# A stack of attention and feed-forward blocks on eight cores: the rotary stage's softmax division moved to GpSimd, a table load moved ahead of its waits, and four engine orders rewritten

## Chip, cores and metric

One Trainium2 chip, all eight cores, each running the same program on its own part of the data. The metric is the device time in microseconds of the slowest core. In this text PE is TensorE, DVE is VectorE, ACT is ScalarE and POOL is GpSimd, as the profile names them.

## What is computed

The reference takes x of 2 x 2048 x 128 and adds four blocks to it in turn: a dense attention, a feed-forward with blockwise FP4 rounding, a windowed transformer block and, last, a stack of six layers of local attention with rotary tables, each followed by a gated feed-forward. Only the last of these is touched. One of its layers, cut to what matters:

```
# attention half, x has tokens shifted by one in half of its features
q, k, v = split(x @ Wqkv)                      # 16 heads of 64
q = l2norm(q) * qs ; k = l2norm(k) * ksc
q = q * cos * scale + rotate_half(q) * sin * scale
k = k * cos / scale + rotate_half(k) * sin / scale
# windows of 32 queries against 64 keys (own window and the one before)
attn = softmax(8 * q k^T + mask) ; x = x + (attn v) @ Wo
# feed-forward half, again on shifted tokens
xn = layernorm(x) * g + b
a, gate = split(xn @ W1 + b1)
x = x + (a * gelu(gate)) @ W2 + b2
```

The softmax is computed as maximum, subtraction, exponential, sum, reciprocal and a multiplication by the reciprocal. That multiplication is the operation that changes its engine.

## The kernel before

Each core holds six tiles of 128 tokens with 128 features, and the function `rotary_stage` walks over **items**: a pair of layer and tile, 32 in all (six tiles in the first two layers, five in the other four). Every engine has its own instruction stream, a loop over t written out by hand in the order in which that engine works through the parts of several items at once; an iteration t of the loop handles the projections of item t, the scores of item t-1, the softmax of item t-2 (its maximum at the end of iteration t-1), the attention and output projection of item t-3 and the feed-forward of item t-4. Engines are held together by semaphores only: a part waits for counts (`wait_ge`) and is never reordered. So what an engine does is fixed by this order, and a wait in one part holds up everything behind it on that engine.

The parts, with their lines in the profile:

- PE: `x_transpose` (L1931 to L1933) brings a tile into feature order. `qk_chunk` 0 to 3 (L1942) make 512 columns each of q and k in two PSUM banks that take turns; chunk c waits until DVE has rotated chunk c-2. `v_chunks` (L1999) make v. `qk_features` 0 to 3 (L1949) transpose the normalised q and k. `scores` (L1962, L1969), `attend` (L1986, L1989), `project` (L2007), `shift_rows` (L2016 to L2019), `normed_features` (L2026), `hidden` (L2035) and `down` (L2044) follow the formulas above. The small results share two PSUM banks in a fixed turn (`turn`, `bank_read`): a writer waits for the reader of the bank's use before. So chunk 2 of the features waits for the copy of chunk 0, chunk 3 for that of chunk 1, `down` for the copy of chunk 2 and `shift_rows` for the copy of chunk 3.
- ACT: `square` (L2088) of each projection chunk, `features` (L2096, the copies of the transposed chunks), `root` (L2117, L2120), `ln_root` (L2124, L2126), `probabilities` (the exponential, L2131), `next_keys` (L2141), `o_copy` (L2136), `v_copy` (L2146), `make_band` (six copies, L2156), `gain` (L2112) and `gelu`: two waits, a table load (L2102), three gelus (L2104), and a second table load (L2106) that brings back the table of ln and exp.
- DVE: `rotate` (two products, L2217, and a sum of squares, L2220, for each of four chunks), `maximum` (L2247, L2250), `softmax` (sum L2261, reciprocal L2263, product L2265), `turn_probabilities` (a 32x32 block transpose, L2272), `attention_sum` (L2277), `gate` (L2229), `feed_sum` (L2235), `row_moments` (L2240, L2243), `norm_rows` (L2256), `x_copy` (L2207).
- POOL: `rotated_sum` (two additions for each chunk, L2320), `clamp` (L2342), `normalise_rows` (one product for each chunk, L2349), `tables` (L2312), and two of the eight band copies (L2329).

SP only issues the weights of the next layers; its stream isn't touched.

The lines that the change speaks of most, on DVE:

```
def softmax(t):
    dve.wait_ge(exped, upto(t))
    nc.vector.tensor_reduce(sm[:, :], heads(pr[:, :]), AX.X, ALU.add)
    dve.drain()
    nc.vector.reciprocal(rs[:, :], sm[:, :])
    dve.drain()
    nc.vector.tensor_tensor(out=heads(pn[:, :]), in0=heads(pr[:, :]), in1=bcast(rs[:, :], W),
                            op=ALU.mult).then_inc(scaled, 1)
```

Of the kernel before, what the change touches and what calls it, by code (L numbers as in the profile page):

```python
# [1799 lines left out]
def rotary_stage(nc, R, sets, tab, const):  # L1800
# [13 lines left out]
    with ExitStack() as ctx:  # L1814
# [38 lines left out]
        zeroed = k.sem("zeroed")  # L1853
# [69 lines left out]
        def _(pe):  # L1923
# [124 lines left out]
            for t in range(-1, n_items + 4):  # L2048
                if has(t, n_items):
                    x_transpose(t)  # L2050
                if has(t - 1, n_items):
                    qk_chunk(t - 1, 3)
                if has(t, n_items):
                    qk_chunk(t, 0)
                if has(t - 3, n_items):
                    attend(t - 3)
                if has(t, n_items):
                    qk_chunk(t, 1)
                if has(t - 4, n_items):
                    normed_features(t - 4)  # L2060
                if has(t - 3, n_items):
                    project(t - 3)
                if has(t - 4, n_items):
                    hidden(t - 4)
                if has(t - 1, n_items):
                    qk_features(t - 1, 0)
                if has(t, n_items):
                    v_chunks(t)
                if has(t - 1, n_items):
                    qk_features(t - 1, 1)  # L2070
                    qk_features(t - 1, 2)
                if has(t, n_items):
                    qk_chunk(t, 2)
                if has(t - 1, n_items):
                    qk_features(t - 1, 3)
                if has(t - 4, n_items):
                    down(t - 4)
                if has(t - 1, n_items):
                    scores(t - 1)
                if has(t - 3, n_items):  # L2080
                    shift_rows(t - 3)

        @block.scalar
        def _(act):
# [13 lines left out]
            def gelu(t):  # L2098
                wait_weights(act, 2, t)
                act.wait_ge(gate_ps, upto(t))  # L2100
                act.wait_ge(h_sb, upto(t - 1, NJ2))
                nc.scalar.preload_act_table_set("gelu_and_others")  # L2102
                for j, m in enumerate(JW2):
                    nc.scalar.activation(gl[0:m, j, :], pS[0:m, 0, j * P:(j + 1) * P], ACT.Gelu,  # L2104
                                         bias=here[t].b1g[0:m, j:j + 1]).then_inc(gate_sb, 1)
                nc.scalar.preload_act_table_set("natural_log_exp_and_others")  # L2106
# [54 lines left out]
            for t in range(-1, n_items + 4):  # L2161
                if has(t - 4, n_items):
                    gelu(t - 4)
                if has(t - 1, n_items):
                    features(t - 1, 0)
# [3 lines left out]
                if has(t - 1, n_items):  # L2169
                    features(t - 1, 1)  # L2170
                    features(t - 1, 2)
                if has(t, n_items):
                    square(t, 2)
                if has(t - 1, n_items):
                    features(t - 1, 3)
# [7 lines left out]
                if has(t - 1, n_items):  # L2183
                    probabilities(t - 1)
                    next_keys(t - 1)
                if has(t - 2, n_items):
                    o_copy(t - 2)
                if has(t, n_items):
                    root(t)
                if has(t + 1, n_items):  # L2190
                    square(t + 1, 0)
                if has(t - 3, n_items):
                    gain(t - 3)
                if has(t + 1, n_items):
                    square(t + 1, 1)

        @block.vector
        def _(dve):
# [60 lines left out]
            def softmax(t):  # L2259
                dve.wait_ge(exped, upto(t))  # L2260
                nc.vector.tensor_reduce(sm[:, :], heads(pr[:, :]), AX.X, ALU.add)  # L2261
                dve.drain()
                nc.vector.reciprocal(rs[:, :], sm[:, :])  # L2263
                dve.drain()
                nc.vector.tensor_tensor(out=heads(pn[:, :]), in0=heads(pr[:, :]), in1=bcast(rs[:, :], W),  # L2265
                                        op=ALU.mult).then_inc(scaled, 1)

            def turn_probabilities(t):
                dve.drain()
# [10 lines left out]
            for t in range(-1, n_items + 4):  # L2280
                if has(t - 1, n_items):
                    rotate(t - 1, 3)
# [11 lines left out]
                if has(t, n_items):  # L2294
                    rotate(t, 1)
                    rotate(t, 2)
                if has(t - 4, n_items):
                    feed_sum(t - 4)
                if has(t - 3, n_items):
                    row_moments(t - 3)  # L2300
                if has(t + 1, n_items):
                    x_copy(t + 1)
                if has(t - 1, n_items):
                    maximum(t - 1)

        @block.gpsimd
        def _(pool):
# [31 lines left out]
            pool.drain()  # L2339
            def clamp(t):  # L2340
# [13 lines left out]
            for t in range(n_items + 2):  # L2354
                if has(t - 1, n_items):
                    rotated_sum(t - 1, 3)
                    normalise_rows(t - 1, 0)
                    normalise_rows(t - 1, 1)
                    normalise_rows(t - 1, 2)
                    normalise_rows(t - 1, 3)  # L2360
                if has(t, n_items):
                    rotated_sum(t, 0)
                if has(t + 1, n_items):
                    tables(t + 1)
                if has(t - 2, n_items):
                    make_band(t - 2)
                if has(t, n_items):
                    rotated_sum(t, 1)
                    rotated_sum(t, 2)
                    clamp(t)  # L2370
# [121 lines left out]
```

## Time and profile before

| | us |
|---|---|
| median of 3 runs | 2049.7 (2043.55 to 2056.39) |
| the profiled execution, whole | 2055.72 |
| its span on the slowest core (core 2) | 2053.9 |
| spans of all cores | 2031.5 to 2053.9 |
| busy on core 2: PE, DVE, ACT, POOL | 1695.1, 1503.6, 1424.2, 544.4 |
| first x_copy of the rotary stage (L2207), last | 1377.9, 1970.7 |

The profiled execution is one run, 6.0 us above the median. The rotary stage takes the last third of the span, from 1377 us on. Start times in the timelines count from the span's start. Within one engine an instruction may start before the one ahead of it has ended, so the distance between two starts is what an instruction costs in a full stream, and its own duration is what somebody on another engine waits for.

### The profile page before, as it was taken

To read this page: it belongs to the slowest core of one execution; us is meant where nothing else is said; L and a number is where in the kernel's file an instruction comes from. 1 tells how busy PE (TensorE), PEld (TensorE's weight loads), DVE (VectorE), ACT (ScalarE), POOL (GpSimd) and SP (SyncE) were. 2 spreads that over 40 slices of the span, in tenths; PEclk is the share of its full clock that TensorE was granted. 3 is DMA by queue.
4 is the path that set the end of the run, shared out by engine and by line. 5 is a ranking of instruction groups with operands and counts; after the bars stand their busy time and mean duration, and the time that the engine had idled before them with its cause. 6 is when DMAs were issued, how large, how long until landed. Compare 5 with 4: busy or idle time off the path is not lost. (4 is left out here: it accounts for less than half of the span.)

```text
span 2053.9 us, 52004 instructions; the slowest of 8 cores (2031.5 to 2053.9 us)
## 1 busy us (share of the span) xinstructions
PE 1695.1 (83%) x21213; PEld 981.7 (48%) x21213; DVE 1503.6 (73%) x2250; ACT 1424.2 (69%) x2672; POOL 544.4 (27%) x905
## 2 busy tenths in 40 slices
PE   3279999999999964438997679748999999999986
PEld 2012222222222233226886567634776666667665
DVE  5589999999999658973544545446777888888772
ACT  2069999999999963214675357625777888888874
POOL 3000101111010000100000300036565666666660
PEclk8579999999999986668999899967889999999996
DMA  3100000000000020003001210010000101110000
GB/s 101 62 1 2 2 23 11 2 20 15 1 2 1 1 43 1 0 0 94 3 3 33 51 30 2 2 50 24 33 14 13 35 23 36 26 42 13 2 2 7
DMA packets 57981, 42.50 MB, mean 21 GB/s; under 512 B 26420, under 2 KB 53496, under 8 KB 56976
## 3 DMA queue, kind: packets, MB, share of 16 engines
q1 hardware_dynamic: 57476, 38.38, 6.8%
q8 instruction: 169, 2.77, 0.5%
q10 hardware_dynamic: 268, 0.79, 0.1%
q14 instruction: 68, 0.56, 0.1%
HBM read 34.01 MB, written 5.05 MB: 19 GB/s over the span
## 5 line engine op out<-in xcount | busy, mean ns | idle before, releaser
L1050 DVE TENSOR_REDUCE fa_mxb<-fa_pM 128x2 f32<-128x1024 f32 x512 | 593.4, 1219 | 40.2 <-PE fa_pM L929 39.7
L1038 ACT ACTIVATE fa_pexp<-fa_pS 128x512 f32<-128x512 f32 x1024 | 542.0, 597 | 31.5 <-PE fa_pS L967 17.4
L979 PE MATMUL fa_pO<-fa_pexp,A_vst 128*32 128x256 f32 x4096 | 331.7, 392 | 8.0 <-ACT fa_oS L1029 5.8
L929 PE MATMUL fa_pM<-A_kst,A_qst 51*128 51x512 bf16 x1024 | 266.0, 397 | 50.5 <-DMA A_kst<-k_parts 32.7
L967 PE MATMUL fa_pS<-A_qst,A_kst 51*128 51x512 bf16 x1024 | 285.3, 387 | 2.7 <-ACT A_qst L1017 1.8
L2320 POOL TENSOR_TENSOR D_qc<-D_qc,D_qs 128x256 f32<-128x256 f32 x256 | 180.1, 725 | 34.0 <-DVE D_ss L2220 29.1
L967 PEld LDWEIGHTS fa_pS<-A_qst,A_kst 51*128 51x128 bf16 x1024 | 71.9, 93 | 233.3 <-ACT fa_pexp L1038 190.7
L979 PEld LDWEIGHTS fa_pO<-fa_pexp,A_vst 128*32 128x32 f32 x4096 | 84.6, 108 | 177.8 <-issue 111.3
L875 POOL CAST fa_mpart<-fa_mx 128x4 bf16<-128x4 f32 x64 | 12.3, 193 | 549.9 <-DVE fa_mx L1054 549.9
L2349 POOL TENSOR_TENSOR D_qn<-D_qc,D_rn 128x512 f32<-128x512 f32 x128 | 154.9, 1238 | 11.5 <-ACT D_rn L2120 7.4
L1942 PE MATMUL D_pj<-D_wqk,D_xs 128*128 128x512 f32 x256 | 142.7, 662 | 4.5 <-DVE D_ss L2220 2.9
L2217 DVE TENSOR_TENSOR D_qc<-D_pj,D_rot_q 128x512 f32<-128x512 f32 x128 | 87.3, 682 | 62.9 <-ACT D_sq L2088 59.9
L1949 PE MATMUL D_pt<-ident,D_qn 128*128 128x128 f32 x512 | 83.4, 290 | 28.0 <-ACT D_qT L2096 23.4
L2088 ACT ACTIVATE D_sq<-D_pj 128x512 f32<-128x512 f32 x128 | 77.1, 603 | 41.1 <-PE D_pj L1942 41.0
L2156 ACT COPY D_band<-D_pT 32x512 f32<-32x512 f32 x160 | 98.5, 615 | 2.3
L1949 PEld LDWEIGHTS D_pt<-ident,D_qn 128*128 128x128 f32 x512 | 61.6, 146 | 79.0 <-ACT D_qT L2096 52.6
L1017 ACT CAST A_qst<-fa_pS 3x256 bf16<-3x256 f32 x128 | 46.6, 364 | 69.0 <-PE fa_pS L938 66.8
L1986 PE MATMUL D_pO<-D_band,D_v 128*64 128x128 f32 x1024 | 86.5, 293 | 2.3 <-ACT D_band L2156 2.3
L929 PEld LDWEIGHTS fa_pM<-A_kst,A_qst 51*128 51x128 bf16 x1024 | 52.5, 94 | 74.7 <-DVE fa_mxb L1050 36.8
L2217 DVE TENSOR_TENSOR D_qs<-D_pj,D_rot_q 128x512 f32<-128x512 f32 x128 | 86.9, 679 | 0.0
L2220 DVE TENSOR_REDUCE D_ss<-D_sq 128x8 f32<-128x512 f32 x128 | 86.2, 673 | 0.0
L2007 PEld LDWEIGHTS D_pt<-D_wo,D_oT 128*128 128x128 f32 x512 | 64.2, 204 | 17.2 <-ACT D_oT L2136 14.5
(295 smaller groups left out, 3259.3 us busy)
## 6 DMA issues: line engine op xcount, KB each, us to landing
D_wqk<-L_ffn_Wqkv SPq DMA_DIRECT2D x6, 1024.0 KB, 5.2
D_wv<-L_ffn_Wqkv SPq DMA_DIRECT2D x6, 512.0 KB, 6.0
D_wo<-L_ffn_Wo SPq DMA_DIRECT2D x6, 512.0 KB, 4.0
D_w<-L_ffn_W SPq DMA_DIRECT2D x6, 341.0 KB
A_qst<-q_parts SPq DMA_DIRECT2D x28, 64.0 KB
A_kst<-k_parts SPq DMA_DIRECT2D x14, 128.0 KB
q_parts<-sp_parts SPq DMA_DIRECT2D x4, 384.0 KB, 2.8
k_parts<-sp_parts SPq DMA_DIRECT2D x12, 128.0 KB, 2.7
```

The lines of the kernel that those rows point to most:

```text
L929: last = nc.tensor.matmul(pair_bank(i)[:, r, :], qst[rows, gi % 2, jj, q0:q0 + P], kst[rows, gi % 2, jj, kb * 512:(kb + 1) * 512], start=T ...
L967: nc.tensor.matmul(score_bank(i), kst[rows, par, j // 2, kt * P:(kt + 1) * P], qst[rows, par, j // 2, q0:q0 + QC], start=True, stop=True). ...
L979: last = nc.tensor.matmul(pO[32 * j:32 * j + 32, cols], vst[:, n // NQ % 2, kt, j, :], pe_[:, kt % 2, j, cols], start=(kt == 0 and half == ...
L1038: nc.scalar.activation(pe_[:, kt % 2, j, :], score_bank(place["scores", n, kt, j]), ACT.Exp, scale=float(HD0) ** -0.5).then_inc(e_sb, 1)
L1050: nc.vector.tensor_reduce(mxb[:, qt, 2 * jj:2 * jj + 2, kb], pair_bank(i), AX.X, ALU.max).then_inc(max_sb, 1)
L1942: nc.tensor.matmul(pj[:, c % 2, :], xs[:, t % 2, :], here[t].wqk[:, c * 512:(c + 1) * 512], start=True, stop=True).then_inc(projected, 1)
L1949: last = nc.tensor.transpose(bank(f"c{c}", t)[:, i * P:(i + 1) * P], qn[:, c, i * P:(i + 1) * P], const["ident"][:, :])
L1986: nc.tensor.matmul(o, v[:, t % 4, cols], band[:, h, :], start=True, stop=False, skip_group_check=True)
L2156: last = nc.scalar.copy(*band_copy(q, own))
L2217: nc.vector.tensor_tensor(out=d[:, c, :].rearrange("p (h d) -> p h d", d=HD), in0=src, in1=table[:, o:o + HD].unsqueeze(1).broadcast_to([P ...
L2320: last = nc.gpsimd.tensor_tensor(out=a[:, :, e, :], in0=a[:, :, e, :], in1=b[:, :, 1 - e, :], op=ALU.add)
L2349: nc.gpsimd.tensor_tensor(out=qn[:, c, :].rearrange("p (h d) -> p h d", d=HD), in0=qc[:, c, :].rearrange("p (h d) -> p h d", d=HD), in1=bc ...
```

## The change

The product of the exponentials with the reciprocals leaves DVE and becomes a POOL instruction, with a new semaphore `summed` from the reciprocal to it; `turn_probabilities` on DVE waits for `scaled`, which POOL now sets. The gelu's table load stands ahead of the gelu's waits. The loops of PE, ACT, DVE and POOL get new orders; which instructions they contain is else the same. The diff, without its context:

```diff
 # semaphores
+        zeroed, summed = k.sem("zeroed"), k.sem("summed")
 # PE loop
                     x_transpose(t)
-                if has(t - 1, n_items):
-                    qk_chunk(t - 1, 3)
-                if has(t, n_items):
-                    qk_chunk(t, 0)
                 if has(t - 3, n_items):
                     attend(t - 3)
                 if has(t, n_items):
+                    qk_chunk(t, 0)
+                if has(t - 4, n_items):
+                    normed_features(t - 4)
+                if has(t, n_items):
                     qk_chunk(t, 1)
                 if has(t - 4, n_items):
-                    normed_features(t - 4)
+                    hidden(t - 4)
                 if has(t - 3, n_items):
                     project(t - 3)
-                if has(t - 4, n_items):
-                    hidden(t - 4)
-                if has(t - 1, n_items):
-                    qk_features(t - 1, 0)
                 if has(t, n_items):
                     v_chunks(t)
                 if has(t - 1, n_items):
+                    qk_features(t - 1, 0)
                     qk_features(t - 1, 1)
-                    qk_features(t - 1, 2)
                 if has(t, n_items):
                     qk_chunk(t, 2)
                 if has(t - 1, n_items):
+                    qk_features(t - 1, 2)
                     qk_features(t - 1, 3)
                 if has(t - 4, n_items):
                     down(t - 4)
+                if has(t - 3, n_items):
+                    shift_rows(t - 3)
                 if has(t - 1, n_items):
                     scores(t - 1)
-                if has(t - 3, n_items):
-                    shift_rows(t - 3)
+                if has(t, n_items):
+                    qk_chunk(t, 3)
 # ACT
             def gelu(t):
+                nc.scalar.preload_act_table_set("gelu_and_others")
                 wait_weights(act, 2, t)
                 act.wait_ge(gate_ps, upto(t))
                 act.wait_ge(h_sb, upto(t - 1, NJ2))
-                nc.scalar.preload_act_table_set("gelu_and_others")
 # ACT loop
                     gelu(t - 4)
-                if has(t - 1, n_items):
-                    features(t - 1, 0)
                 if has(t, n_items):
                     v_copy(t, 0)
                     v_copy(t, 1)
                 if has(t - 1, n_items):
+                    features(t - 1, 0)
                     features(t - 1, 1)
-                    features(t - 1, 2)
                 if has(t, n_items):
                     square(t, 2)
                 if has(t - 1, n_items):
+                    features(t - 1, 2)
                     features(t - 1, 3)
...
                 if has(t - 1, n_items):
+                    next_keys(t - 1)
                     probabilities(t - 1)
-                    next_keys(t - 1)
                 if has(t - 2, n_items):
                     o_copy(t - 2)
+                if has(t - 3, n_items):
+                    gain(t - 3)
                 if has(t, n_items):
                     root(t)
                 if has(t + 1, n_items):
                     square(t + 1, 0)
-                if has(t - 3, n_items):
-                    gain(t - 3)
-                if has(t + 1, n_items):
                     square(t + 1, 1)
 # DVE
                 nc.vector.tensor_reduce(sm[:, :], heads(pr[:, :]), AX.X, ALU.add)
                 dve.drain()
-                nc.vector.reciprocal(rs[:, :], sm[:, :])
-                dve.drain()
-                nc.vector.tensor_tensor(out=heads(pn[:, :]), in0=heads(pr[:, :]), in1=bcast(rs[:, :], W),
-                                        op=ALU.mult).then_inc(scaled, 1)
+                dve.wait_ge(scaled, upto(t - 1))
+                nc.vector.reciprocal(rs[:, :], sm[:, :]).then_inc(summed, 1)
             def turn_probabilities(t):
-                dve.drain()
+                dve.wait_ge(scaled, upto(t))
 # DVE loop
             for t in range(-1, n_items + 4):
+                if has(t - 2, n_items):
+                    maximum(t - 2)
+                if has(t, n_items):
+                    x_copy(t)
                 if has(t - 1, n_items):
                     rotate(t - 1, 3)
...
                     rotate(t, 1)
                     rotate(t, 2)
+                if has(t - 3, n_items):
+                    row_moments(t - 3)
                 if has(t - 4, n_items):
                     feed_sum(t - 4)
-                if has(t - 3, n_items):
-                    row_moments(t - 3)
-                if has(t + 1, n_items):
-                    x_copy(t + 1)
-                if has(t - 1, n_items):
-                    maximum(t - 1)
 # POOL
+            def probabilities(t):
+                pool.wait_ge(summed, upto(t))
+                pool.wait_ge(p_T, upto(t - 1))
+                nc.gpsimd.tensor_tensor(out=heads(pn[:, :]), in0=heads(pr[:, :]), in1=bcast(rs[:, :], W),
+                                        op=ALU.mult).then_inc(scaled, 1)
 # POOL loop
                 if has(t - 1, n_items):
+                    rotated_sum(t - 1, 2)
+                    clamp(t - 1)
                     rotated_sum(t - 1, 3)
+                if has(t - 2, n_items):
+                    probabilities(t - 2)
+                if has(t - 1, n_items):
                     normalise_rows(t - 1, 0)
                     normalise_rows(t - 1, 1)
                     normalise_rows(t - 1, 2)
                     normalise_rows(t - 1, 3)
+                if has(t - 2, n_items):
+                    make_band(t - 2)
+                if has(t + 1, n_items):
+                    tables(t + 1)
                 if has(t, n_items):
                     rotated_sum(t, 0)
-                if has(t + 1, n_items):
-                    tables(t + 1)
-                if has(t - 2, n_items):
-                    make_band(t - 2)
-                if has(t, n_items):
                     rotated_sum(t, 1)
-                    rotated_sum(t, 2)
-                    clamp(t)
```

The rest of the `softmax`, `maximum` and `make_band` bodies is unchanged.

## Rows read from the trace of the kernel before

**Rows 1.** the stage on core 2 in two stretches: us, busy us of PE, PEld, DVE, ACT, POOL, clock, DMA
```profile
1378.00:1560.00 182.00, 169.73 (x2057) 117.35 (x2057) 135.05 (x222) 124.72 (x227) 113.97 (x150) 0.81 0.09 28
1560.00:1970.00 410.00, 381.07 (x5764) 277.34 (x5763) 330.16 (x570) 337.37 (x615) 269.11 (x339) 1.00 0.08 24
```

**Rows 2.** timeline of PE, one item: start, us, engine, line, operation [idle before]
```profile
1718.63 0.27 PE L1931 MATMUL D_pt<-ident,Y 128*64 128x128 f32 x1
...
1719.26 1.98 PE L1942 MATMUL D_pj<-D_wqk,D_xs 128*128 128x512 f32 x4
1721.17 0.66 PE L1986 MATMUL D_pO<-D_band,D_v 128*64 128x128 f32 x8
...
1725.16 2.05 PE L2007 MATMUL D_pt<-D_wo,D_oT 128*128 128x128 f32 x16
1727.05 1.49 PE L2035 MATMUL D_pS<-D_xnT,D_w 128*128 128x128 f32 x12
1728.38 0.60 PE L1949 MATMUL D_pt<-ident,D_qn 128*128 128x128 f32 x4
...
1730.53 0.60 PE L1949 MATMUL D_pt<-ident,D_qn 128*128 128x128 f32 x4
1732.02 0.66 PE L1949 MATMUL D_pt<-ident,D_qn 128*128 128x128 f32 x4 [0.89 <-ACT D_qT L2096]
1732.51 1.02 PE L1942 MATMUL D_pj<-D_wqk,D_xs 128*128 128x512 f32 x2
1733.49 0.66 PE L1949 MATMUL D_pt<-ident,D_qn 128*128 128x128 f32 x4
1734.07 0.91 PE L2044 MATMUL D_pt<-D_w,D_hT 128*128 128x128 f32 x6
...
1737.41 0.27 PE L1931 MATMUL D_pt<-ident,Y 128*64 128x128 f32 x1
```

**Rows 3.** timeline of ACT, the same item
```profile
1720.42 0.60 ACT L2088 ACTIVATE D_sq<-D_pj 128x512 f32<-128x512 f32 x1 [1.79 <-PE D_pj L1942]
...
1727.90 1.28 ACT L2102 ACT_TABLE_LOAD   x1 [1.05 <-PE D_pS L2035]
...
1733.77 0.65 ACT L2088 ACTIVATE D_sq<-D_pj 128x512 f32<-128x512 f32 x1
1734.26 0.64 ACT L2096 COPY D_kT<-D_pt 128x512 f32<-128x512 f32 x1
```

**Rows 4.** what PE waited for, 1560 to 1970 us: total, times, longest
```profile
PE D_pt L1949 <- ACT D_qT L2096: 18.8, 21, 0.9
```

**Rows 5.** timeline of PE at the lower granted clock
```profile
1495.46 0.75 PE L1949 MATMUL D_pt<-ident,D_qn 128*128 128x128 f32 x4 [0.19 <-ACT D_qT L2096]
```

**Rows 6.** timeline of DVE, the item before
```profile
1699.52 1.21 DVE L2247 TENSOR_REDUCE D_mx<-D_pS 128x16 f32<-128x1024 f32 x1
...
1705.34 0.25 DVE L2263 RECIPROCAL D_rs<-D_sm 128x16 f32<-128x16 f32 x1
...
1707.05 1.25 DVE L2272 STREAM_TRANSPOSE D_pT<-D_pn 128x1024 f32<-128x1024 f32 x1 [0.16 <-issue]
...
1710.18 0.85 DVE L2229 SCALAR_TENSOR_TENSOR D_hT<-D_pS,D_b1a,D_gl 128x128 f32<-128x128 f32 x3
```

**Rows 7.** timeline of POOL, two single instructions, and the group of line 894
```profile
1705.73 2.06 POOL L2349 TENSOR_TENSOR D_qn<-D_qc,D_rn 128x512 f32<-128x512 f32 x1 [0.17 <-POOL D_qc L2320]
...
1956.57 1.04 POOL L2349 TENSOR_TENSOR D_qn<-D_qc,D_rn 128x512 f32<-128x512 f32 x1 [1.30 <-ACT D_rn L2120]
...
L894 POOL TENSOR_TENSOR A_w_sg<-A_w_sg,A_w_hs x1: 2096/2096/2096, 719.0 to 719.0; 128x1120 f32<-128x1120 f32 x1
```

**Rows 8.** timeline of the end of the stage, ACT and PE
```profile
2017.15 1.28 ACT L2102 ACT_TABLE_LOAD   x1 [4.07 <-PE D_pS L2035]
...
2015.83 1.96 PE L2035 MATMUL D_pS<-D_xnT,D_w 128*128 128x128 f32 x12
...
2024.43 1.12 PE L1986 MATMUL D_pO<-D_band,D_v 128*64 128x128 f32 x8 [2.04 <-ACT D_band L2156]
```

More of the change, by code:

```diff
@@ L1852, in rotary_stage @@
         a_ps, h_sb, f_ps, f_sb = k.sem("a_ps"), k.sem("h_sb"), k.sem("f_ps"), k.sem("f_sb")
-        zeroed = k.sem("zeroed")
+        zeroed, summed = k.sem("zeroed"), k.sem("summed")
         w_in = [[k.sem(f"{part}_in{i}") for i in range(2)] for part in ("projections", "output", "feed")]
```

## The prediction

> **What bounds the kernel now.** I first read the spans of the cores and the two stretches of the rotary stage. From 1560 to 1970 us TensorE is granted 1.00, its full 2.4 GHz, and is busy for 381 of 410 us; DVE is busy for 330, ACT for 337, POOL for 269 [rows 1]. From 1378 to 1560 us core 2, the slowest, was granted 0.81 [rows 1]. So PE is the fullest engine, and the question is how much of its time is waiting.
>
> The timeline of PE answers it. One item, from one `x_transpose` to the next, takes 1737.41 - 1718.63 = 18.78 us, and in it PE waits once: 0.89 us before feature chunk 2, for ACT's copy of chunk 0, whose PSUM bank it wants [rows 2]. The list of PE's waits shows the same wait 21 times in 410 us, up to 0.9 us each, 18.8 us in all [rows 4]. The second feature chunk took 1.49 us from its start to the start of the third, where an unhindered one takes 0.49 [rows 2], so the wait costs 1.00 us, and PE's own work is **17.78 us an item**. It can't be beaten by any order at this clock.
>
> Why is ACT's copy late? ACT waits 1.05 us for the gate matmuls, and only then loads the gelu table for 1.28 us [rows 3]; three gelus and a second load follow, and the copy of chunk 0 stands behind them. The loop is: PE up to `hidden`, ACT's load, gelus, load and copy, PE's chunk 2.
>
> **The new order on PE.** I lay the item out anew from these starts. `x_transpose` 0.63, `attend` + chunk 1 + `normed_features` 3.99, chunk 0 0.96 (half of the pair's 1.91), `project` 1.89, `hidden` 1.33, one feature chunk with `v_chunks` 2.15, the other feature chunk 0.49: chunk 2 of the projections starts at 11.44 us of the item. It takes 0.98, features 2 and 3 0.58 + 0.49, so `down` could start at 13.49. `down`, `shift_rows` and `scores` are 3.34 together and chunk 3 0.96: 17.79 us, which is the old sum again [rows 2].
>
> The old wait goes: ACT now makes the v copies and the copies of chunks 0 and 1 before square 2, and chunk 0's bank is wanted by feature chunk 2 only after a further 0.98 us of projection. What is late next is `down`, which needs the copy of chunk 2. ACT starts a square 1720.42 - 1719.26 = 1.16 us after its projection starts when it waits for it, goes on 0.49 us later, and the copy takes 0.64 [rows 2, 3]; with 0.05 us to get to PE the bank is free at 11.44 + 1.16 + 0.49 + 0.64 + 0.05 = 13.78, 0.29 us after 13.49. So the item comes to 17.79 + 0.29, say **18.07 us**: 0.71 less than now.
>
> **The table load ahead of its waits.** `hidden` now starts at 5.6 us, since `project` stands behind it, and the gate matmuls are seen 0.85 us after its start (1727.90 - 1727.05) [rows 2, 3], at 6.4. ACT first has square 1 to do: its projection starts at 4.6, so the square ends at 4.6 + 1.16 + 0.6 = 6.4. The load then begins when the gates are ready anyway. In the steady part I cost the edit at nothing (0 to -1.28 us an item; none of it can reach the end, since PE is full). It hides only where ACT waits long, at the end of the stage.
>
> **The product on POOL.** DVE loses an instruction and gains a wait. No row shows a 128x1024 product on POOL. Near it are 128x512 in 1.04 us and 128x1120 in 2.10 [rows 7]: (2.10 - 1.04) / 608 = 1.74 ns an element, so 1.04 + 512 x 1.74 ns = **1.93 us**. Bounds: 1.04 below, as for half of the elements, and 1.93 + 1.02 = 2.95 above, if it is held up like the first normalisation, which took 2.06 instead of 1.04 [rows 7]. I take 1.93. The queue behind the wait on DVE is the block transpose, `attention_sum`, `rotate(t, 0)` and `gate`; PE's chunk 2 waits for that rotation. The sum: scores end 0.96 before the item (chunk 3 is behind them), DVE starts the maximum at -0.85. From there to the reciprocal are 1705.34 - 1699.52 = 5.82 us, with `x_copy` 0.21 and the reciprocal 0.29 6.3: the sums reach POOL at 5.5 [rows 6]. POOL's own clamp and last rotated sum are done by then, as the rotation that they wait for ends 1.9 us before. 1.93 + 0.04 later, at 7.4, DVE transposes, until 8.6. `project` ends at 8.80, so `attention_sum` starts at 8.9 whatever POOL does; with it and the rotation (2.0) chunk 2's bank is free at 11.0, 0.47 before 11.44. DVE transpose to rotation was 1710.18 - 1707.05 = 3.13 us [rows 6], which agrees. POOL may thus be 0.3 + 0.47 = 0.77 us later, up to 2.7 us for the product, at no cost.
>
> Behind the product POOL has four normalisations. Before, the first of them ran beside DVE's product and took 2.06 us; where it started as that product ended it took 1.04 [rows 7]. DVE's other operations read PSUM or only one operand of SBUF, so I take 4 x 1.02: done at 11.5. Feature chunk 3 wants the last at 13.0. The loop over scores, maximum, rotation, product and normalisation so has 1.5 us to spare.
>
> The Trainium skill, "SBUF — State Buffer", section "SBUF: two separate sides", has VectorE and GpSimd share a pair of ports that one instruction holds to its end, a VectorE operation with two SBUF inputs among them. By that rule, the two durations agree, the collision leaves with the product; without it the normalisations end at 12.5, still ahead of 13.0, and the sum stays.
> The skill's "GPSIMD Engine Reference", section "Engine selection", speaks against the change: two-input elementwise work is about twice slower on GpSimd. An estimate by that page from the 1.23 us of DVE is 2.45 us, within the 0.77 us of room, so the time would be the same.
>
> **Start and end of the stage.** At the lower clock PE waits only 0.19 us of an item [rows 5]; I take 0.1 us for each of some 8 items, 1 us. The filling of the pipeline (two to four items, where PE waits for others) I take at 0, within 3 either way. At the end PE has gaps and everything is on the path. ACT waited 4.07 us before the load of one of the last gelus, which started only when `hidden`, behind `project`, had begun at 2015.83; behind it stood the bands for the last attention, which PE got at 2024.43 after 2.04 us of waiting [rows 8]. There the preload saves its 1.28 us on each of the last three gelus, 3.8 us, and `hidden` ahead of `project` (1.89) saves that once in full and about half once more, 3: 7 us together, between 3 and 10.
>
> **The sum.** 21 items in the stretch at full clock x 0.71 = 14.9, lower clock 1, end 7: 23 us off the profiled 2055.7, 2032.7. That execution lies 6.0 above the median, so against the median of 2049.7 I forecast **2026.5 us**, 1.1% less.
>
> **Rivals.**
> A. As forecast: PE full but for 0.3 us. Chance 0.56; its own range 2015 to 2038.
> B. Another wait takes the place of the one removed. ACT's work is 337 of 410 us [rows 1], 16.1 an item, in a stiffer order: `gain` stands ahead of root and squares, and each wait for PE in it delays the rest; `shift_rows` and `attend` have little room (the bands end 0.5 us ahead). If 0.4 of the 0.71 is lost again, 21 x 0.3 + 7 = 13 us remain: 2036. For it: nearly every margin is under 0.8 us. Against: none is below 0. Chance 0.26.
> C. POOL's product decides: beyond 2.7 us each 0.1 is on the path of chunk 2. At 2.95 the item takes 18.3 (2031); at 3.4 all is lost but the end; from 3.75 the kernel is slower than before; at 4.5, 18.07 + 1.8 = 19.9, 21 x 1.1 - 7 = 16 us slower, 2066. For it: 2.06 us for 512 elements was seen. Against: nothing of DVE runs beside it, as DVE waits. Chance 0.05.
> D. The lower clock lasts. With PE's gap gone, an item at 0.81 would take about 20.5 us; if 21 items did so, 21 x 1.7 - 8 = 28 us slower, 2078. Against: 410 us at 1.00 with PE at 93% [rows 1]. Chance 0.04.
> E. No core has the slow start of core 2. Its eight items cost about 15 us; part of that is in every median here, so 2012. Chance 0.09.
>
> **How the numbers follow.** The range reaches from E to B's far side, with C's mild form: 2010 to 2044. A measurement of this kernel can tell about 1%, 20.5 us, so faster by over 1% means below 2029.2: most of A (0.47), all of E and a little of B: 0.60. Within 1%: 0.32. Slower: C and D, 0.08.
>
> **What would show it.** In the profile after, PE's wait for the copy of q is gone, one of about 0.3 us before `down` for a copy of k stands instead, an item takes 17.8 to 18.2 us at full clock, POOL's product 1.7 to 2.1 us, all normalisations 1.04 us, and DVE idles about 2 us before the transpose. The table load has no wait before it and the gelu in the steady part none or nearly none. The last iterations are 7 us shorter. I am wrong if an item takes over 18.5 us at a clock of 1.00, if chunk 2 of the projections waits for DVE's sums, or if the product takes over 2.7 us.

## The result, and the profile after

The changed kernel takes 1993.11 us, the median of 4 runs, against 2048.15 us for 4 runs of the kernel before: the ratio is **0.972** (95% interval 0.968 to 0.977), 55 us less. Forecast were 1.1% less, 2026.5 us, in a range of 2010 to 2044: the sign was right, the size under half of what came. One of the four executions (2087.24 us) ran with a lower clock on one die (0.852 to 0.860 against 0.92), and every ratio in this text compares executions without that.

The profiled execution took 1992.04 us. First its view of the cores (span, mean granted clock of TensorE):

```profile
core 2: 1986.0 us, clock 0.922
```

All eight lie between 1979.7 and 1990.2 us; there is no core with the slow start that core 2 had before [rows 1]. Core 0 has none in either execution, so the two are compared there. The kernel before, the stretch from 1560 to 1910 us on core 0 (columns: us, busy us of PE, PEld, DVE, ACT, POOL, clock, DMA share, GB/s):

```profile
1560.00:1910.00 350.00, 326.96 (x4850) 238.23 (x4850) 286.69 (x497) 290.85 (x530) 235.31 (x295) 1.00 0.10 26
```
The kernel after, the same view and stretch:

```profile
1560.00:1910.00 350.00, 336.17 (x5297) 256.57 (x5297) 281.13 (x513) 315.52 (x573) 269.15 (x337) 1.00 0.09 26
```

At the same clock PE goes from 327 to 336 busy us of 350, ACT from 291 to 316; DVE falls from 287 to 281, POOL rises from 235 to 269. The stretch holds 350 / 18.78 = 18.6 items before and 350 / 17.40 = 20.1 after, so PE was busy for 17.5 us of an item before and for 16.7 after.

The timeline of PE after, one item of core 4 (start, us, engine, line, operation, idle before), answers to [rows 2]:

```profile
1683.60 0.27 PE L1931 MATMUL D_pt<-ident,Y 128*64 128x128 f32 x1
...
1690.19 1.95 PE L2007 MATMUL D_pt<-D_wo,D_oT 128*128 128x128 f32 x16
1691.98 1.88 PE L1999 MATMUL D_pO<-D_wv,D_xs 128*128 128x512 f32 x4
1693.70 1.04 PE L1949 MATMUL D_pt<-ident,D_qn 128*128 128x128 f32 x8
1694.57 1.02 PE L1942 MATMUL D_pj<-D_wqk,D_xs 128*128 128x512 f32 x2
1695.43 1.04 PE L1949 MATMUL D_pt<-ident,D_qn 128*128 128x128 f32 x8
1696.85 0.91 PE L2044 MATMUL D_pt<-D_w,D_hT 128*128 128x128 f32 x6 [0.38 <-ACT D_kT L2095]
1697.59 0.33 PE L2016 MATMUL D_pt<-D_mid,ident 128*128 128x64 f32 x2
...
1701.00 0.27 PE L1931 MATMUL D_pt<-ident,Y 128*64 128x128 f32 x1
```

From one `x_transpose` to the next it is 1701.00 - 1683.60 = 17.40 us; it was 18.78. The features of chunks 0 and 1 (1693.70) and of 2 and 3 (1695.43) now start without idle time, so the wait of 0.89 us is gone, and the one that the prediction put in its place, before `down`, for the copy of k, is there with 0.38 us. The list of PE's waits on the same core, 1560 to 1915 us, shows nothing else that grew ("issue" is time in which PE waited for nothing that the profile shows; such gaps were there before, too: 4.1 us in 4 times on core 0):

```profile
PE D_pt L2044 <- ACT D_kT L2095: 7.6, 20, 0.4
PE D_pS L1969 <- issue: 5.5, 6, 1.4
```

ACT after, in the same item, answers to [rows 3]:

```profile
1688.99 1.07 ACT L2087 ACTIVATE D_sq<-D_pj 128x512 f32<-128x512 f32 x2
1690.07 1.28 ACT L2098 ACT_TABLE_LOAD   x1
1691.37 0.88 ACT L2103 ACTIVATE D_gl<-D_pS,D_b1g 128x128 f32<-128x128 f32 x3
1692.26 1.28 ACT L2105 ACT_TABLE_LOAD   x1
1693.56 1.07 ACT L2145 COPY D_v<-D_pO 128x512 f32<-128x512 f32 x2
1694.52 1.09 ACT L2095 COPY D_qT<-D_pt 128x512 f32<-128x512 f32 x2
1695.63 0.60 ACT L2087 ACTIVATE D_sq<-D_pj 128x512 f32<-128x512 f32 x1
1696.13 1.07 ACT L2095 COPY D_kT<-D_pt 128x512 f32<-128x512 f32 x2
```

The table load at 1690.07 has no wait ahead of it, and from there to the copies of k (1696.13) ACT is busy without a gap. DVE after, in the same item, answers to [rows 6]:

```profile
1691.04 1.25 DVE L2267 STREAM_TRANSPOSE D_pT<-D_pn 128x1024 f32<-128x1024 f32 x1 [2.01 <-POOL D_pn L2338]
...
1693.58 0.68 DVE L2217 TENSOR_REDUCE D_ss<-D_sq 128x8 f32<-128x512 f32 x1
```

POOL after, in the same item, answers to [rows 7]:

```profile
1689.11 1.90 POOL L2338 TENSOR_TENSOR D_pn<-D_pr,D_rs 128x1024 f32<-128x1024 f32 x1
1690.97 4.05 POOL L2350 TENSOR_TENSOR D_qn<-D_qc,D_rn 128x512 f32<-128x512 f32 x4
```

POOL's product took 1.90 us (1.93 was the estimate), the four normalisations 4.05 (4 x 1.02 = 4.08), DVE waited 2.01 us for the product.

Where the 55 us come from is best seen on one core without a slow start, core 0. From the first to the last `x_copy` it took 577.8 us before and 536.5 after, 41.3 less: the median item is 18.79 and 17.40 us, which over the last 27 distances between items makes 37, and the first four make 3 more (60.2 and 57.1). From the last `x_copy` to the end of the span it took 80.9 and 70.3 us, 10.6 less. The rest, 2.8 us, lies ahead of the stage, where nothing was changed.

### The profile page after: what moved, and what is told of

Its sections match the earlier page's. It is cut to its first block and busy times, and to the rows that moved or that the text cites. A ratio compares the mean times of both kernels' runs of the same rounds, so it can differ in the third digit from the quotient of the medians.

```text
span 1990.2 us, 51972 instructions; the slowest of 8 cores (1979.7 to 1990.2 us)
## 1 busy us (share of the span) xinstructions
PE 1650.1 (83%) x21213; PEld 966.2 (49%) x21213; DVE 1457.4 (73%) x2218; ACT 1427.2 (72%) x2672; POOL 577.7 (29%) x937
## 5 line engine op out<-in xcount | busy, mean ns | idle before, releaser
L1038 ACT ACTIVATE fa_pexp<-fa_pS 128x512 f32<-128x512 f32 x1024 | 542.0, 597 | 31.5 <-PE fa_pS L967 17.5
L2350 POOL TENSOR_TENSOR D_qn<-D_qc,D_rn 128x512 f32<-128x512 f32 x128 | 129.5, 1043 | 0.2 <-POOL D_qc L2315 0.2
L1986 PE MATMUL D_pO<-D_band,D_v 128*64 128x128 f32 x1024 | 95.8, 287 | 3.1 <-ACT D_band L2155 2.3
L2087 ACT ACTIVATE D_sq<-D_pj 128x512 f32<-128x512 f32 x128 | 72.7, 592 | 27.2 <-PE D_pj L1942 26.6
L2267 DVE STREAM_TRANSPOSE D_pT<-D_pn 128x1024 f32<-128x1024 f32 x32 | 39.9, 1245 | 64.8 <-POOL D_pn L2338 64.8
L1986 PEld LDWEIGHTS D_pO<-D_band,D_v 128*64 128x64 f32 x1024 | 75.5, 139 | 3.8 <-ACT D_band L2155 3.3
```

The costliest lines, as they stand in the source:

```text
L1038: nc.scalar.activation(pe_[:, kt % 2, j, :], score_bank(place["scores", n, kt, j]), ACT.Exp, scale=float(HD0) ** -0.5).then_inc(e_sb, 1)
L1986: nc.tensor.matmul(o, v[:, t % 4, cols], band[:, h, :], start=True, stop=False, skip_group_check=True)
L2350: nc.gpsimd.tensor_tensor(out=qn[:, c, :].rearrange("p (h d) -> p h d", d=HD), in0=qc[:, c, :].rearrange("p (h d) -> p h d", d=HD), in1=bc ...
```

## Experiments

"Item" is the median distance of two `x_copy` over the last 27 of 31, with the same value within 0.01 on nearly all cores of a run; "end" is the time from the last `x_copy` to the span's end, a mean of the eight cores: 82 us before, 70.6 after. For e7 and e9 items and spans are given and no ratio.

**The changed kernel again (a0_after).** 

> The changed kernel again, as the base of this set on its own chip. All theories: ratio to the kernel before 0.972, an item of the rotary stage 17.40 us at a granted clock of 1.00, from the last x_copy to the span's end 69 to 71 us on a core at full clock. It also tells whether the slow start that core 2 had before (eight items at 0.81) is absent here again.

Ratio 0.971 (0.962 to 0.980), item 17.40 us. Single cores with a lower mean clock are seen again in other kernels: 0.905 on core 5 of e2, and 0.910 on core 2 of b5, which waits less than the changed kernel. And the kernel before ran without one, too: an execution with 0.915 to 0.918 on every core took 2042.7 us. So the slow start comes and goes by execution and isn't undone by the change.

**The table load alone (e1_load_only).** The kernel before, with

```diff
             def gelu(t):
+                nc.scalar.preload_act_table_set("gelu_and_others")
                 wait_weights(act, 2, t)
                 act.wait_ge(gate_ps, upto(t))
                 act.wait_ge(h_sb, upto(t - 1, NJ2))
-                nc.scalar.preload_act_table_set("gelu_and_others")
```

> The kernel before with one edit: the gelu's table load ahead of the gelu's waits. Theory 1 (the load is the loop of the kernel before: ACT idles 1.05 us before it and PE 0.89 us behind it): the item falls from 18.78 to about 17.8 us, the end loses 3.8 us, time 2048 - 21 x 1.0 - 8 x 0.2 - 4, about 2015 to 2022. Theory 2 (the load matters only with the new orders, since ACT's other copies are just as late for PE): the item stays above 18.4, time above 2036.

Ratio 0.983 (0.976 to 0.990); item 17.75 us, 1.03 less than before, and end 72.8 us, 9 less, where 3.8 was expected. Theory 1. In its timeline of ACT (core 5) the load has no wait:

```profile
1688.99 1.28 ACT L2099 ACT_TABLE_LOAD   x1
1690.29 0.87 ACT L2104 ACTIVATE D_gl<-D_pS,D_b1g 128x128 f32<-128x128 f32 x3
```
Its list of PE's waits, 1560 to 1950 us (total, times, longest), has no ACT in it:

```profile
PE D_pS L1969 <- issue: 6.0, 5, 1.4
PE D_pt L2016 <- issue: 1.5, 1, 1.5
PE D_pO L1986 <- issue: 0.7, 1, 0.7
PE D_pj L1942 <- DVE D_ss L2220: 0.4, 2, 0.2
```

So the one moved line is worth more than half of the whole change. It is also the test of the floor in the prediction: in the old order PE without a wait takes 17.75 us an item (17.78 forecast).

**The product back on DVE (e3_product_back).** The changed kernel, with

```diff
-                dve.wait_ge(scaled, upto(t - 1))
-                nc.vector.reciprocal(rs[:, :], sm[:, :]).then_inc(summed, 1)
+                nc.vector.reciprocal(rs[:, :], sm[:, :])
+                dve.drain()
+                nc.vector.tensor_tensor(out=heads(pn[:, :]), in0=heads(pr[:, :]), in1=bcast(rs[:, :], W),
+                                        op=ALU.mult).then_inc(scaled, 1)
...
-                dve.wait_ge(scaled, upto(t))
+                dve.drain()
...
-                if has(t - 2, n_items):
-                    probabilities(t - 2)
```

> The changed kernel with the product of the softmax back on DVE, orders and load as changed. Theory A (the move is worth nothing in the steady part, as both ways the transposed probabilities come well before they are needed): item 17.4 to 17.5 us, time within 4 us of the changed kernel. Theory B (the move is the gain: DVE is relieved of 1.4 us and POOL's first normalisation of the 1.0 us of collision): item 18.2 us or more, time at least 20 us above the changed kernel.

Ratio 0.972 (0.964 to 0.980); item 17.40 us, end 68.7. The move is worth nothing an item. At the end it costs 1.9 us in the mean of the cores (66.7 to 72.9 us here, 68.7 to 74.1 in the changed kernel); in the kernels before and e2 the same difference is 0.4. That the longer product stands on the path there isn't shown. Theory A.

**The product alone on POOL (e2_product_only).** The kernel before with the same edit the other way round, POOL's `probabilities(t - 2)` standing ahead of the normalisations.

> The kernel before with the product of the softmax on POOL, ahead of the normalisations, and nothing else. Theory A (the product's engine doesn't matter; in the kernel before the loop runs over PE and ACT): item stays 18.78 us, the first normalisation falls from 2.06 to 1.04 us, time within 8 us of before. Theory B (DVE's relief counts): item at most 18.3 us.

Ratio 1.000 (0.999 to 1.001), item 18.79 us. The collision did go. The group of POOL's normalisations on the page of e2, product on POOL (busy us, mean ns of one):

```profile
L2353 POOL TENSOR_TENSOR D_qn<-D_qc,D_rn 128x512 f32<-128x512 f32 x128 | 129.4, 1042 | 0.4 <-ACT D_rn L2120 0.2
```
The same group on the page of e3, product on DVE:

```profile
L2346 POOL TENSOR_TENSOR D_qn<-D_qc,D_rn 128x512 f32<-128x512 f32 x128 | 158.8, 1269 | 7.3 <-ACT D_rn L2119 6.8
```

1.04 us against 1.27 in the mean, that is one in four delayed by about 0.9 us. In e3, as in the kernel before, nobody waits for a normalisation. In e2 PE does, as they stand behind the product now (core 5, list of PE's waits, 1560 to 1900 us):

```profile
PE D_pt L1949 <- ACT D_qT L2096: 8.3, 18, 0.5
PE D_pt L1949 <- POOL D_qn L2353: 3.9, 17, 0.2
```

The first feature chunk starts 0.40 us later behind `hidden` (1.73 us from start to start against 1.33, medians of all cores) and takes 0.03 more; from the second to the third it is 0.43 less (1.06 against 1.49), as the wait for ACT's copy is shorter by that much. So the item stayed the same because the loop over ACT hid what the move cost PE, not because the move cost nothing. That is Theory A's number, with half of its reason.

**The load back behind its waits (e4_load_back).** The changed kernel with the edit of e1 undone.

> The changed kernel with the table load back behind the gelu's waits. By the schedule of the prediction ACT reaches the load when the gate matmuls are ready, so the steady item stays at 17.4 us and only the end grows, by 1.28 us for each of three gelus, 4 us in all: about 1997. If instead the load ahead of the waits is what shortens the item, it goes to 18.2 us or more and the time to 2015 or more.

Ratio 0.972 (0.959 to 0.986), item 17.40 us, end 71.9: 1.3 us more, not 4. The 1.3 us is less than the cores of one execution differ by at the end (68.7 to 74.1 in the changed kernel). In the new order the load's place is worth nothing an item, as forecast; the orders and the load take away the same wait.

**One engine's order alone.** e5 is the kernel before with PE's new loop, e7 the changed kernel with PE's old loop, e9 the changed kernel with ACT's old loop (the diffs are the parts of the change's diff under those headings).

> The kernel before with PE's new order alone. If PE's order carries the rest of the gain by itself, the item is 17.4 to 17.8 us. If it needs the other engines' orders (DVE's maximum here stands behind the copy of x, which PE now makes only after scores and chunk 3, so DVE starts it 1.5 us later, against 0.47 us of room before chunk 2), the item is 18.3 us or more.

> The changed kernel with PE's old order. Theory 1 (PE's order is what lets its weights be loaded ahead, and puts the gates early enough for ACT): item 17.75 us, as with the load alone in the kernel before, or more. Theory 2 (the order of ACT is what counts): item 17.4 to 17.5 us.

> The changed kernel with ACT's old loop order. If the orders only work as a set (PE's new order with the rest old gave 19.88 us, the reverse 21.8), the item is 18.0 us or more, above what the load alone gave in the kernel before (17.75). If ACT's order is of little weight, 17.4 to 17.6 us.

e5: ratio 1.011 (1.008 to 1.013), item 19.88 us: slower than before. e7: item 21.8 us, spans 2123 to 2134 us, worse than either kernel and worse than expected of it. e9: item 18.49 us, spans 2016 to 2027. In e5 DVE waits up to 6.5 us for the tile's transposition, with all that is queued behind, as the list of DVE's waits shows (1560 to 1900 us):

```profile
DVE D_xs L2206 <- PE D_pt L1933: 49.8, 17, 6.5
```

PE's and ACT's orders pay only together with the rest. DVE's and POOL's orders were not tried apart.

**The copy for `down` first (e6_copy_first).** The changed kernel with `features(t - 1, 2)` ahead of `square(t, 2)` on ACT.

> The changed kernel with the copy of feature chunk 2 ahead of square 2 on ACT. The one wait that PE has left in an item (0.38 us for that copy, with its weight load, 0.55 us from one start to the next) should go: item 16.9 to 17.1 us, 27 x 0.4 = 11 us less, about 1982. Rival: square 2 then comes 0.6 us later and DVE's rotation of chunk 2 with it, the moments and the maximum move, and the item stays at 17.3 to 17.5 us.

Ratio 0.981 (0.978 to 0.984), item 17.66 us: slower than the changed kernel by 0.26. PE's wait shrank by less than 0.1 us (6.3 us in 19 times, 7.6 in 20 before), and DVE now waited up to 0.4 us for the square. The rival's item, and a little worse. With the square out of its way ACT waits for the feature chunk itself (timeline of ACT, e6, core 4):

```profile
1685.86 0.59 ACT L2095 COPY D_kT<-D_pt 128x512 f32<-128x512 f32 x1 [0.47 <-PE D_pt L1949]
```

So two ways lead to this copy, over the square and over feature chunk 2, and they are hardly 0.1 us apart. What grew on PE is `down`, 0.98 us to the start of `shift_rows` instead of 0.74: `shift_rows` waits for the copy of chunk 3, which now stands behind the square.

**ACT relieved (b1_v_on_dve, b2_v_dve_product_back).** In b1 the second half of v is copied by DVE:

```diff
                 if has(t, n_items):
                     v_copy(t, 0)
-                    v_copy(t, 1)
 # DVE
                     rotate(t, 2)
+                    v_half_copy(t)
```

> The changed kernel with the copy of v's second half moved from ACT to DVE, behind DVE's rotation of chunk 2, with a semaphore of its own. ACT is busy without a gap from the gain to the copy of feature chunk 2, so that copy should come 0.5 us earlier and PE's last wait go. Theory W (a wait costs PE its idle time and the weight load that can't be made ahead): the item loses 0.38 + about 0.15, to 16.85 to 16.95 us; time 27 x 0.5 = 13 us under the changed kernel, about 1979. Theory I (only the idle time counts): 17.02 us. Rival: DVE, with 0.6 us more ahead of the maximum, becomes the loop and the item stays at 17.3 us or more.

> As b1_v_on_dve, with the product of the softmax back on DVE. DVE then has no idle wait for POOL but 1.4 us of work in its place; by the schedule the transposed probabilities come 0.5 us earlier than over POOL. If DVE's chain is the loop once PE's wait has gone, this is shorter than b1 by 0.1 us an item or more; if PE is the loop in both, the two are equal within 3 us.

Items 17.40 us in both, ratios 0.974 (0.972 to 0.976) and 0.973 (0.971 to 0.974). Neither theory: the wait stayed, with its 0.38 us. The rival's item, but not for its reason: PE waits for ACT as before, and not for DVE. ACT has room now, but it waits for chunk 2 itself before it can square it (timeline of ACT, b1, core 1):

```profile
1660.44 0.60 ACT L2089 ACTIVATE D_sq<-D_pj 128x512 f32<-128x512 f32 x1 [0.22 <-PE D_pj L1942]
1660.93 1.07 ACT L2097 COPY D_kT<-D_pt 128x512 f32<-128x512 f32 x2
```

So the loop is inside the item, as the prediction worked it out: chunk 2, its square (or, as e6 shows, feature chunk 2, almost as late), the copy of k, `down`. ACT's amount of work has no part in it.

**The product twice (e8_product_twice).** POOL makes the product, drains, and makes it again, with the same result.

> The changed kernel with POOL making the product twice, 1.9 us more. The prediction gave the product 0.77 us of room before PE's chunk 2 waits for the rotation. If that holds, the item grows by 1.9 - 0.8 = 1.1 us at most, less what it takes from the wait before the down projection, to 18.1 to 18.5 us, and PE waits for DVE's sums. If POOL has no room, 19.3 us; if it is out of reach altogether, 17.4 us.

Ratio 1.002 (1.001 to 1.004), item 19.28 us: 1.88 more for the 2.05 us by which the second product and its drain (1662.42 - 1660.37 us between the two starts) put off the normalisations. There is next to no room. PE waits in three places now (e8, list of PE's waits, 1560 to 1900 us):

```profile
PE D_pt L1949 <- POOL D_qn L2353: 10.3, 29, 0.4
PE D_pj L1942 <- DVE D_ss L2217: 7.8, 15, 0.5
...
PE D_pt L2044 <- ACT D_kT L2095: 6.5, 17, 0.4
```

The room to the rotation was 0.3 us: in the changed kernel DVE's rotation of chunk 0 ended at 1693.58 + 0.68 = 1694.26, and chunk 2 started at 1694.57. The item grew by nearly the whole delay all the same, because a wait costs PE more than its idle time: PE's idle time in an item rose by 1.23 us (the medians of its four waits over all cores, added up), the item by 1.88.

**`down` in a bank of its own (b4_down_own_bank, b5_down_bank_v_dve).** What was open by then was PE's own work. b4 takes the cause of the last wait away; the kernel computes all that it did. With `down` out of the turn `shift_rows` and `x_transpose` also get other predecessors in the two shared banks, and `attend` a new wait:

```diff
-        turn = [..., ("c3", 1), ("down", 4), ("shift", 3)]
+        turn = [..., ("c3", 1), ("shift", 3)]
 # down(t)
-                bank_read(pe, "down", t)
+                if has(t + 4, n_items):
+                    pe.wait_ge(v_sb, upto(t + 4, 2, -1))
...
-                    last = nc.tensor.matmul(bank("down", t)[:, 0:D], hT[0:m, j, :], ...)
+                    last = nc.tensor.matmul(pO[:, 0, 0:D], hT[0:m, j, :], ...)
 # attend(t)
+                if has(t - 2, n_items):
+                    pe.wait_ge(f_sb, upto(t - 2))
```

`feed_sum` reads the same place. b5 has b1's edit as well.

> The changed kernel with the result of the down projection in the PSUM bank of v's first half, free by then, instead of the shared pair: PE's only wait in an item, for the copy of feature chunk 2, has no cause any more, and nothing is added. Theory W (in PE's new order a wait costs its idle 0.38 us and also 0.15 us for a weight load not made ahead; PE's own work is 16.85 us, 0.9 less than the old order's 17.75): item 16.85 to 16.95 us, time about 1980. Theory I (PE's own work doesn't depend on waits; only the 0.38 us go): 17.02 us. Rival: ACT, busy for 16.3 us, is just behind and gives the next wait, for the copies of k before the shift or the scores: item 17.1 to 17.3 us.

> As b4_down_own_bank, with the second half of v copied on DVE, which gives ACT 0.5 us of room. If PE's own work is the bound in both, equal to b4 within 3 us (item 16.85 to 16.95); if ACT bounds b4, this one is shorter by 0.1 us an item or more.

b4: 1977.16 us, ratio **0.964** (0.962 to 0.967), item 16.89 us, end 70 us. b5: ratio 0.965 (0.962 to 0.968), item 16.99, 0.10 above b4, which neither of its expectations had; why stays open, but more room for ACT gains nothing. In b4 the wait is gone, PE goes from one part to the next (timeline of PE, b4, core 0):

```profile
1686.71 1.02 PE L1942 MATMUL D_pj<-D_wqk,D_xs 128*128 128x512 f32 x2
1687.57 1.04 PE L1949 MATMUL D_pt<-ident,D_qn 128*128 128x128 f32 x8
1688.44 0.83 PE L2047 MATMUL D_pO<-D_w,D_hT 128*128 128x128 f32 x6
1689.11 0.33 PE L2018 MATMUL D_pt<-D_mid,ident 128*128 128x64 f32 x2
```

0.51 us went, not 0.38: theory W. b4 is the best kernel of the study, 16 us below the changed one.

## Why the prediction was wrong

**What was right.** The wait that bounds the kernel before is the one named: e1, which removes it and nothing else, takes 1.03 us off an item, where 1.00 was read off the rows. Its replacement stood before `down`, 0.38 us of idle time; the forecast gap was 0.29. The product took 1.90 us for 1.93, the normalisations 1.04 us each, DVE waited 2 us, and the move is worth nothing an item (e3). The load is worth nothing an item in the new order (e4).

**The step that failed** is "PE's own work is 17.78 us an item. It can't be beaten by any order at this clock." The number is right for the old order: e1 runs at 17.75. In the new order it is 16.89 (b4), so the changed kernel runs at 16.89 + 0.51 = 17.40, where 17.79 + 0.29 = 18.07 was forecast. The mis-sized term is 0.71 us an item, measured 1.38.

Why an order can change PE's own work shows where weights are loaded. In the kernel before the loads of parts that wait for ACT start with their first product, not ahead of it (the weight loads of PE, to be held against the starts 1725.16, 1733.49 and 1734.07 in [rows 2]):

```profile
1725.15 1.86 PEld L2007 LDWEIGHTS D_pt<-D_wo,D_oT 128*128 128x128 f32 x16 [0.51 <-ACT D_oT L2136]
...
1733.48 0.42 PEld L1949 LDWEIGHTS D_pt<-ident,D_qn 128*128 128x128 f32 x4 [0.78 <-ACT D_qT L2096]
1734.04 0.74 PEld L2044 LDWEIGHTS D_pt<-D_w,D_hT 128*128 128x128 f32 x6
```

After, the semaphores have come earlier, and the load runs beside the product in front of it (weight loads of PE after; the products start at 1690.19 and 1695.43):

```profile
1690.09 1.86 PEld L2007 LDWEIGHTS D_pt<-D_wo,D_oT 128*128 128x128 f32 x16
...
1695.17 0.41 PEld L1949 LDWEIGHTS D_pt<-ident,D_qn 128*128 128x128 f32 x2 [0.40 <-ACT D_qT L2095]
```

`project` then costs 1.79 us from start to start instead of 1.89, a projection chunk ahead of the features 0.86 instead of 0.98, `down` 0.67 in b4 instead of 0.89. On PE's own rows a load that comes late in this way leaves no idle time, as the product in front is still shown as running (1732.51 + 1.02 = 1733.53 in [rows 2], past the start at 1733.49). It stands only on the rows of the weight loads.

The item taken apart, from the start of each part to the start of the next one (us, medians over the items of all eight cores from 1560 to 1910 us):

| part | e1: old order, load moved | changed | b4: new order, no wait |
|---|---|---|---|
| `x_transpose` and `attend` | 3.43 | 3.33 | 3.44 |
| the four projection chunks | 3.85 | 3.65 | 3.65 |
| `normed_features` | 0.22 | 0.11 | 0.11 |
| `project` | 1.89 | 1.79 | 1.79 |
| the four feature chunks | 1.97 | 2.29 | 1.75 |
| `down` | 0.89 | 0.74 | 0.67 |
| `hidden`, `v_chunks`, `shift_rows`, `scores` | 5.50 | 5.49 | 5.49 |
| item | 17.75 | 17.40 | 16.89 |

The columns of the changed kernel and of b4 have one order and show what a wait costs in it. From the last feature chunk to `down` it is 0.98 us with the wait and 0.44 without, 0.54 for 0.38 of idle time; the load of `down` starts 0.03 us ahead of its product with the wait (first line, changed kernel, core 4) and 0.10 without (second line, b4, core 0):

```profile
1696.82 0.74 PEld L2044 LDWEIGHTS D_pt<-D_w,D_hT 128*128 128x128 f32 x6 [0.59 <-issue]
1688.34 0.75 PEld L2047 LDWEIGHTS D_pO<-D_w,D_hT 128*128 128x128 f32 x6
```

`down` itself takes 0.07 less, `x_transpose` and `attend` together 0.11 more, and that makes the 0.51 us. The same stretch without idle time, but with the load only 0.03 us ahead, takes 0.58 us in the old order (kernel before and e1), 0.14 more than in b4. So a load that isn't ahead costs some 0.14 to 0.16 us whether or not PE is seen to idle.

Between the old order and the new one (columns e1 and b4) the item loses 0.86 us. About 0.6 of it stands where a load started 0.00 to 0.03 us ahead of its product and now starts at least 0.1 ahead: `normed_features` and `project` 0.21, the feature chunks 0.22, chunk 2 of the projections 0.11, `down` itself 0.07. Another 0.10 is chunk 1, which now stands behind `normed_features` and not behind `attend`; behind `attend` a load was never ahead in any kernel here, and in nearly every item nothing was waited for, so this is the order and not a wait. The last 0.15 is from `down` to what follows it, where both the neighbour and ACT's copy of k changed; it isn't told apart.

**The count.** The sum took 21 items at full clock and 8 at the lower one, from the profiled core 2. The cores that have no slow start make 27 or more of them, which at 0.71 us is 4 us. With that 4 us, 0.67 x 27 = 18 us from the item, 4 at the end, 3 from the first items and 3 ahead of the stage this makes up the 32 us between 23 and 55. (The forecast's own subtraction, 2032.7 - 6.0, gives 2026.7 and not 2026.5.)

**The end.** Forecast 7 us, measured 11. The load alone takes 9 off in the old order (e1) and 1.3 in the new one (e4), so the two parts of that sum don't add: PE's order gives 8 by itself (e5, 74.4 us).

**The room of the product.** 0.77 us was forecast, as 0.47 from the end of the rotation to chunk 2 and 0.3 from the transpose to the end of `project`. The first is 0.31: chunk 2 starts 1694.57 - 1683.60 = 10.97 us into the item and not 11.44. The second is gone: `project` ends 8.4 us into the item and not 8.8, before the transpose does (1691.04 + 1.25 - 1683.60 = 8.69). The 1.5 us that the normalisations had to spare shrink in the same way: they end at 11.42 as forecast (11.5), but the last feature chunk starts at 12.3 and not 13.0. It is the same error, PE faster than the sum of its old starts; here it takes room away. That POOL's product stayed off the path was a closer thing than forecast.

**Rivals.** B, C and D didn't come. E's condition came, as no core has a slow start after, but its 15 us did not: an execution of the kernel before without a slow start took 2042.7 us, 5.5 less than the median, and core 0, free of it in both kernels, gained 54.7 us, as much as the medians. A's picture came (PE full but for one short wait), at a time outside of its own range, and none of the signs of being wrong spoke of an item that is too short. The range ended at 2010 because of the floor: no case in it let PE's own work shrink. With the measured item the forecast's own sum would have given 2026.5 - 21 x 0.67 = 2012 us; six more items at 1.38 (8 us), the end (4), the first items (3) and the 3 ahead of the stage bring it to 1994, where 1993 was measured.

## What to carry to other kernels

Before calling the sum of an engine's starts its own work, look at whether the weight loads start ahead of their products: a load that comes late leaves no idle time on the engine's own rows and cost 0.1 to 0.16 us here all the same. A table load (or any fixed cost that needs no data) goes ahead of the wait in front of it: one moved line gave 1.7% here. Orders of several engines are one design: PE's alone made the kernel slower by 1%, together they made it faster. A move that changes nothing may still cost something that a longer wait hides (e2). The next gain came from the bank that made two unrelated parts wait for each other.

## What the runs showed of the hardware

A DVE product with both operands in SBUF held up a POOL product that started beside it: with the DVE product there, one POOL normalisation in four took about 2 us and the mean was 1.24 to 1.28 us in five kernels; without it every kernel had 1.04 to 1.05. The Trainium skill, "SBUF — State Buffer", section "SBUF: two separate sides", describes such a shared pair of ports; the runs agree. They also show what it is worth here: nothing, as in the kernel before and in e3, which have it, no engine waited for that normalisation.

An estimate by the Trainium skill, "GPSIMD Engine Reference", section "Engine selection", was 2.45 us for the product on POOL; it took 1.90 against 1.23 on DVE, a factor of 1.55.
